# A down product by seven block products, a ring of nine result blocks, and a rearranged state stage

**Profiler page.** One profiled execution on the slowest core, in us unless ns is written; L12 is line 12 of the kernel. 1 busy time (PEld: TensorE's weight loads), 2 busy tenths in 40 slices (PEclk: granted clock), 3 DMA queues, 4 the chain that ended last, 5 costly groups with the idle time before them and its releaser, 6 DMA issues.

```text
span 1261.3 us, 16514 instructions; the slowest of 8 cores (1248.1 to 1261.3 us)
## 1 busy us (share of the span) xinstructions
PE 1152.7 (91%) x5312; PEld 528.8 (42%) x5312; DVE 666.2 (53%) x971; ACT 346.7 (27%) x508; POOL 332.6 (26%) x303
## 2 busy tenths in 40 slices
PE   6999895784679999999999999999999999999993
PEld 2444443341334444444444444444444444444441
DVE  3512484854454555544555544666445555445567
ACT  3422445153421222221222221243212222212224
POOL 0026262433113311233311233303333212333000
PEclk9999997987779999999999999999999999999997
DMA  8543423145756221022221175223222210222003
GB/s 257 140 131 122 134 68 134 34 173 153 215 154 173 51 51 33 19 51 51 51 51 28 24 217 118 51 49 136 51 51 50 51 33 19 51 51 51 1 1 133
DMA packets 34179, 107.50 MB, mean 85 GB/s; under 512 B 3120, under 2 KB 10288, under 8 KB 33968
## 3 DMA queue, kind: packets, MB, share of 16 engines
q1 hardware_dynamic: 23728, 68.69, 16.4%
q0 software_dynamic: 10368, 37.75, 16.2%
HBM read 120.06 MB, written 24.12 MB: 114 GB/s over the span
## 4 chain that ended last, share of the span: by engine, by line
PE 80%; DVE 8%; issue 4%; ACT 4%; DMA 3%; DVEq 0%; POOL 0%; SPq 0%; ACTq 0%; POOLq 0%
PE pp L352 43%; PE pp L298 25%; PE pp L197 10%; DMA xl_s<-sx_lo 2%; DVE rows L601 1%; DVE stat L605 1%; ACT rows L415 1%; DVE stat L744 1%; PE pp L232 1%; PE pp L243 1%; DVE acc L739 1%; DMA wlb_f<-wlb 1%; DVE st L587 1%; DVE x_lo L644 1%; DVE sx_lo L644 1%
## 5 line engine op out<-in xcount | busy, mean ns | idle before, releaser
L739 DVE SCALAR_TENSOR_TENSOR acc<-pp,acc 128x512 f32<-128x512 f32 x384 | 259.5, 688 | 213.7 <-PE pp L298 196.8
L298 PE MATMUL pp<-wd_o,h_hi 128*128 128x512 f16 x768 | 292.0, 380 | 21.4 <-DVE acc L739 19.4
L298 PE MATMUL pp<-wd_o,h_lo 128*128 128x512 f16 x768 | 292.1, 380 | 0.0
L352 PE MATMUL pp<-x_hi,wg_o 128*128 128x512 f16 x672 | 256.4, 382 | 15.1 <-DVE rows L601 12.9
L352 PE MATMUL pp<-x_lo,wg_o 128*128 128x512 bf16 x672 | 256.4, 382 | 0.0
L352 PE MATMUL pp<-x_hi,wu_o 128*128 128x512 f16 x672 | 255.9, 381 | 0.0
L352 PE MATMUL pp<-x_lo,wu_o 128*128 128x512 bf16 x672 | 255.5, 380 | 0.0
L856 POOL DMA_DIRECT2D wg_o<-wg x24 | 13.8, 574 | 448.9 <-PE pp L352 448.9
L298 PEld LDWEIGHTS pp<-wd_o,h_hi 128*128 128x128 f16 x768 | 75.3, 98 | 116.3 <-issue 27.2
L298 PEld LDWEIGHTS pp<-wd_o,h_lo 128*128 128x128 bf16 x768 | 75.2, 98 | 89.8 <-issue 0.6
L197 PE MATMUL pp<-u_hi,wlb_hi 128*128 128x512 bf16 x256 | 98.2, 384 | 14.0 <-ACT wlb_hi L442 11.3
(11 more groups left out here) (87 smaller groups left out, 1060.3 us busy)
## 6 DMA issues: line engine op xcount, KB each, us to landing
ut<-u_t SPq DMA_DIRECT2D x32, 512.0 KB, 5.0
wg_o<-wg POOLq DMA_DIRECT2D x24, 512.0 KB, 5.2
wu_o<-wu POOLq DMA_DIRECT2D x24, 512.0 KB, 7.6
wd_o<-wd POOLq DMA_DIRECT2D x24, 512.0 KB, 8.9
rows<-u_r SPq DMA_DIRECT2D x16, 512.0 KB, 7.2
x_s<-rows SPq DMA_DIRECT2D x16, 512.0 KB, 3.1
acc<-x_s SPq DMA_DIRECT2D x2, 4096.0 KB, 23.8
out<-acc SPq DMA_DIRECT2D x16, 512.0 KB, 6.3
```

The lines of the kernel that those rows point to most:

```text
L298: ins = e.matmul(bank(bk), ht[n % 2][:, s], wd_o[n % 3][:, w], start=(k == 0), stop=(k == 3))
L352: ins = e.matmul(two(bank(bk)), wt[:, w], xmov(lo, xi, dc), start=(i == 0 and k in (0, 1, 3)), stop=(i == 7 and k in (3, 5, 6)), skip_grou ...
L739: e.scalar_tensor_tensor(out=acc[m][:, c], in0=bank(bk), scalar=OF, in1=acc[m][:, c], op0=OP.mult, op1=OP.add).then_inc(dve_e, 1)
```

**Timings so far.**

| what | value |
|---|---|
| median of three runs | 1264.89 us |
| the profiled execution's own time | 1262.82 us |
| span of its slowest core (core 1) | 1261.3 us |
| TensorE busy | 1152.7 us, 91% |
| VectorE busy | 666.2 us, 53% |
| ScalarE busy | 346.7 us, 27% |
| GpSimd busy | 332.6 us, 26% |
| chain that ended last: TensorE, VectorE, ScalarE, DMA | 80%, 8%, 4%, 3% |

**Computes.**

```python
lam = sigmoid(u @ Wl.T + bl)              # u: (4, 4096, 1024), Wl: (256, 1024)
Bu  = u @ Wb.T
h_t = lam_t * h_{t-1} + Bu_t              # scan along the 4096 positions
y   = H @ Wc.T + u * Dp
x   = layernorm(u + y)
g, p = x @ (w_gate / 127).T, x @ (w_up / 127).T     # 3072 hidden
x   = layernorm(x + (silu(g) * p) @ (w_down / 127).T)
```

**Change tried.**

- The down product takes the blocks in pairs (2g, 2g+1) for the first 22. Of each block's hidden parts, VectorE makes four sums (`s1` to `s4`), and ScalarE and VectorE split seven operands into high and low parts in place of four. GpSimd makes four sums of the down weights (`down_sums`). A group of two blocks is 28 tiles of four matmuls, each added once by VectorE; some go on accumulating in their bank. The tiles run behind the steps of the two blocks that follow. Blocks 22 and 23 keep the old form (`down_last`).
- `h_hi`, `h_lo` have three slots, the down weights four. The accumulators are nine blocks of 128x1024 in a ring, loaded and stored one at a time, in place of two sets of eight.
- In the state stage all four output blocks of a tile stand together behind the first projection. The low parts of u are all made by VectorE. The first two row tiles have their own buffers. The last tile's output blocks stand in hidden block 0 behind steps 5, 7, 9 and 11, its transposes in block 1. The state's parts have one slot in place of two.
- The first loads of u are cut into 512 columns, each beside its part of the weights.

```diff
+NS = 22
-DN = (0, 0, 1, 1, 2, 1, 1, 2, 1, 1, 2, 1, 1, 2)
+DOWN = ((1, 2, True, (1, 0)), (2, 4, True, (0, 1)), (3, 5, False, (1, 1)), (6, 1, False, (1, 1)),
+        (4, 3, False, (0, 1)), (5, 0, True, (1, 0)), (0, 6, False, (0, 0)))
+DN = ((0, 0, 1, 1, 2, 1, 1, 2, 1, 1, 2, 1, 1, 2), (1, 2, 1, 1, 2, 1, 1, 2, 1, 0, 0, 0, 0, 0))
+DL = (0, 0, 0, 0, 0, 0, 0, 0, 0, 3, 3, 3, 3, 4)
+def made(n):
+    return 7 * min(n, NS) + 4 * max(0, n - NS)
+def tiles_of(n):
+    if n < NS:
+        return 28 * (n // 2 + 1)
+    return 14 * NS + 16 * (n - NS + 1)
...
+    acc = [at(f"acc{k}", AC + 4096 * k, 1024, F32) for k in range(9)]
...
@@ TensorE
                 proj(g, 0)
                 if t:
-                    y_block(t - 1, 0)
-                    y_block(t - 1, 1)
-                proj(g, 1)
-                if t:
-                    y_block(t - 1, 2)
-                    y_block(t - 1, 3)
-                proj(g, 2)
-                proj(g, 3)
+                    for b in range(4):
+                        y_block(t - 1, b, 2 + b % 2)
+                for c in range(1, 4):
+                    proj(g, c)
...
+            def down(g, i):
+                b, k = divmod(i, 7)
+                op, wb, first, _ = DOWN[k]
                 if i == 0:
+                    e.wait_ge(pool_d, 8 * (g + 1))
+                if b == 0:
+                    e.wait_ge(act_h, made(2 * g + 1) + op + 1)
+                    e.wait_ge(dve_l, made(2 * g + 1) + op + 1)
+                if g == 0 and i < 2:
+                    e.wait_ge(act_b, 16)
+                elif 28 * g + i >= 2:
+                    e.wait_ge(dve_e, 28 * g + i - 1)
+                m = 0
+                for n in (2 * g, 2 * g + 1):
+                    for ht in (h_hi, h_lo):
+                        ins = e.matmul(bank(6 + i % 2), ht[n % 3][:, op * 512 + b * P:op * 512 + (b + 1) * P],
+                                       wd_o[n % 4][:, wb * 512:(wb + 1) * 512],
+                                       start=(first and m == 0), stop=(m == 3),
+                                       skip_group_check=True)
+                        m += 1
                 ins.then_inc(pe_dn, 1)
...
+                    if n == 0 and s in (5, 7, 9, 11):
+                        y_block(3, (s - 5) // 2, 3)
+                    if n == 1 and s in (4, 5, 6, 7):
+                        tr(3, s - 4, 3)
+                    if n >= 2:
+                        for _ in range(DN[n % 2][s]):
+                            down(di // 28, di % 28)
                             di += 1
+                    if n == 2 * NQ - 1:
+                        for _ in range(DL[s]):
+                            e.wait_ge(dve_e, di + dl - 1)
+                            down_last(n - 1, dl, 6 + dl % 2)
+                            dl += 1
@@ VectorE
+            def s1(n):
+                e.wait_ge(dve_m, 4 * n + 3)
+                e.tensor_tensor(out=su[0], in0=sg[3], in1=sg[0], op=OP.add).then_inc(dve_s, 1)
+            def s3(n):
+                e.tensor_tensor(out=sg[3], in0=sg[2], in1=sg[3], op=OP.subtract).then_inc(dve_s, 1)
+            def s2(n):
+                e.wait_ge(dve_s, 4 * n + 1)
+                e.tensor_tensor(out=su[2], in0=su[0], in1=sg[2], op=OP.subtract).then_inc(dve_s, 1)
+            def s4(n):
+                e.wait_ge(dve_m, 4 * n + 4)
+                e.wait_ge(dve_s, 4 * n + 3)
+                e.tensor_tensor(out=su[1], in0=sg[1], in1=su[2], op=OP.subtract).then_inc(dve_s, 1)
...
+                    if n and p < NS:
                         if s == 0:
-                            mult(n - 1, 3)
+                            hid_lo(p, 3)
+                            hid_lo(p, 4)
+                            mult(p, 3)
+                            s4(p)
...
@@ GpSimd
-            def ul(g, k):
-                c = slice(k * 1024, (k + 1) * 1024)
-                e.wait_ge(act_uh, 4 * g + k + 1)
-                e.tensor_tensor(out=u_lo[g % 2][:, c], in0=ut[k], in1=u_hi[g % 2][:, c],
-                                op=OP.subtract).then_inc(pool_ul, 1)
...
+            def down_sums(n):
+                w = [wd_o[n % 4][:, k * 512:(k + 1) * 512] for k in range(7)]
+                e.wait_ge(ld_d[n % 4], 16 * (n // 4 + 1))
+                e.tensor_tensor(out=w[4], in0=w[3], in1=w[2], op=OP.subtract).then_inc(pool_d, 1)
+                e.wait_ge(pool_d, 4 * n + 1)
+                e.tensor_tensor(out=w[3], in0=w[1], in1=w[3], op=OP.subtract).then_inc(pool_d, 1)
+                e.tensor_tensor(out=w[5], in0=w[1], in1=w[4], op=OP.subtract).then_inc(pool_d, 1)
+                e.wait_ge(pool_d, 4 * n + 3)
+                e.tensor_tensor(out=w[6], in0=w[0], in1=w[5], op=OP.subtract).then_inc(pool_d, 1)
```

More of the change, by code:

```diff
@@ L62, in at @@
         return nc.alloc_sbuf_tensor_at(name, [P, cols], dt, offset=base + off).ap()
-    X0, R1, R2, R3 = 0, 57344, 57344 + 40960, 57344 + 40960 + 45056
-    SM = R3 + 67584
+    X0, GU = 0, 57344
+    H0 = GU + 28672
+    WD = H0 + 43008
+    AC = WD + 28672
+    WK = AC + 36864
+    SM = WK + 14336
     x_hi = at("x_hi", X0, 4 * 3584, F16)
     x_lo = at("x_lo", X0 + 28672, 4 * 3584, BF16)
+    wg_o = [at(f"wg_o{k}", GU + 14336 * k, 3584, F16) for k in range(2)]
+    wu_o = [at(f"wu_o{k}", GU + 14336 * k + 7168, 3584, F16) for k in range(2)]
@@ L70, in build_nc @@
+    wd_o = [at(f"wd_o{k}", WD + 7168 * k, 3584, F16) for k in range(4)]
+    h_hi = [at(f"h_hi{k}", H0 + 14336 * k, 3584, F16) for k in range(3)]
+    h_lo = [at(f"h_lo{k}", H0 + 14336 * k + 7168, 3584, BF16) for k in range(3)]
+    acc = [at(f"acc{k}", AC + 4096 * k, 1024, F32) for k in range(9)]
+    sg = [at(f"sg{k}", WK + 2048 * k, 512, F32) for k in range(4)]
+    su = [at(f"su{k}", WK + 8192 + 2048 * k, 512, F32) for k in range(3)]
     wlb_f = at("wlb_f", X0, 4096, F32)
     wc_f = at("wc_f", X0 + 16384, 2048, F32)
-    wg_o = [at(f"wg_o{k}", R1 + 14336 * k, 3584, F16) for k in range(2)]
@@ L74, in build_nc @@
[L74 to L102, removed]
@@ L103, in build_nc @@
-    sx_hi = at("sx_hi", R3 + 53248, 3584, F16)
-    sx_lo = at("sx_lo", R3 + 60416, 3584, BF16)
+    ut = [at(f"ut{k}", GU + 4096 * k, 1024, F32) for k in range(4)]
+    wlb_hi = at("wlb_hi", GU + 16384, 4096, BF16)
+    u_hi = [at(f"u_hi{k}", GU + 24576 + 16384 * k, 4096, BF16) for k in range(2)]
+    u_lo = [at(f"u_lo{k}", GU + 32768 + 16384 * k, 4096, BF16) for k in range(2)]
+    sx_hi = at("sx_hi", H0 + 28672, 3584, F16)
+    sx_lo = at("sx_lo", H0 + 35840, 3584, BF16)
+    wlb_lo = at("wlb_lo", WD, 4096, BF16)
@@ new lines, in build_nc @@
+    dp1 = at("dp1", WD + 8192, 1024, F32)
+    s_hi = at("s_hi", WD + 12288, 1024, BF16)
+    s_lo = at("s_lo", WD + 14336, 1024, BF16)
+    rows_w = [at(f"rows{k}", WD + 16384 + 4096 * k, 1024, F32) for k in range(3)]
+    rows_w.append(at("rows3", AC + 8192, 1024, F32))
+    rows_x = [at(f"rowx{k}", X0 + 43008 + 4096 * k, 1024, F32) for k in range(3)]
+    rows_x.append(at("rowx3", X0 + 24576, 1024, F32))
+    rows = [rows_w, rows_x, rows_w, rows_w]
+    wc_hi = at("wc_hi", AC, 2048, BF16)
+    wc_lo = at("wc_lo", AC + 4096, 2048, BF16)
@@ L106, in build_nc @@
+    b1 = [at(f"b1_{k}", AC + 12288 + 8192 * k, 1024, F32) for k in range(2)]
+    b2 = [at(f"b2_{k}", AC + 16384 + 8192 * k, 1024, F32) for k in range(2)]
+    tt = at("tt", AC + 28672, 2048, F32)
+    lam = [at("lam0", WK, 512, F32), at("lam1", WK + 10240, 512, F32)]
+    st_ = [[at("st0_0", WK + 2048, 512, F32), at("st0_1", WK + 6144, 512, F32)],
+           [at("st1_0", WK + 8192, 512, F32), at("st1_1", WK + 12288, 512, F32)]]
     id32 = at("id32", SM, 128, F32)
@@ L132, in build_nc @@
         ld_u = [sem(f"ld_u{k}") for k in range(4)]
+        ld_f = [sem(f"ld_f{k}") for k in range(8)]
         ld_wc, ld_dp, ld_bl = sem("ld_wc"), sem("ld_dp"), sem("ld_bl")
         ld_r = [sem(f"ld_r{k}") for k in range(4)]
+        ld_rx = [sem(f"ld_rx{k}") for k in range(4)]
         st_x = [sem(f"st_x{k}") for k in range(4)]
@@ L157, in build_nc @@
             sem("dve_st2"), sem("act_sd2"), sem("dve_nm2"), sem("act_o"))
-        st_o = sem("st_o")
+        st_o = [sem(f"st_o{k}") for k in range(9)]
         block = E(nc.Block())
@@ L183, in xmov, with dram_block, acc_of @@
             return v[:, :, dc // 2, op, dc % 2, :]
-        def pos_block(tblk):
-            half, b = divmod(tblk, 4)
-            return (b // 2) * 4 + half * 2 + b % 2
+        def dram_block(i):
+            return (i // 4) * 4 + (i % 2) * 2 + (i // 2) % 2
+        def acc_of(m, i):
+            return (8 * m + i) % 9
         @block.tensor
@@ L290, in down, with down_last @@
+            def down_last(n, i, bk):
+                tb, dh = divmod(i, 2)
+                half, b = divmod(tb, 4)
+                if i == 0:
+                    e.wait_ge(ld_d[n % 4], 16 * (n // 4 + 1))
+                    e.wait_ge(act_h, made(n) + 3)
+                    e.wait_ge(dve_l, made(n) + 3)
                 if i == 8:
-                    e.wait_ge(act_h, 4 * n + 4)
```

(246 more changed lines are left out.)

459 lines of the change are left out of this document (218 added, 241 removed).

**Forecast.** The prediction took TensorE to bound the kernel from about 375 us on, with TensorE waiting in the state stage before that. Its sum was 1264.9 - 37.9 - 30 + 6 = 1203 us; it predicted 1205 us, range 1186 to 1230.

**Effect.** The changed kernel takes 1222.02 us (median of 1212.43, 1219.77, 1224.27 and 1284.90 us) beside 1264.03 us before (median of four): 42 us off. Of those, the median span is 1255.4 us before (the eight cores of its profile) and 1207.4 us after (22 cores): 48 us off. The kernel before gave 1255.45 and 1255.6 us on such cores on the two chips that the experiments ran on, so their times are set against 1207.4 us, though the changed kernel itself was not run again there.

The account below looks back on a forecast made before the run.

Parts of the forecast that it names:

- 176 fewer matmuls: Down product, 22 of 24 hidden blocks: 56 matmuls in place of 64, on the path, 176 x 0.2153 = 37.9 us less.
- a shorter state stage: State and normalization stage: output blocks together ahead of three projections put rows and normalization under matmuls; 30 us gained.
- stalls on the adds: Down product: stalls where two banks wait for their VectorE adds, 6 us allowed.
- VectorE's 154 additional operations: Per block four sums and three more low-part subtractions; with 44 fewer adds, net 110 x 0.688 = 76 us, which fits.
- The strongest way to a slower kernel: All 154 new VectorE operations stand ahead of adds TensorE waits for: 106 us, giving 1303 us; chance of slower 0.06.
- the forecast wait: Earlier stage: TensorE waited 31.0 us for normalized rows, part of 61.0 us; rows and normalization would run under matmuls.
- I count half, 30 us, as gained: State stage: of 61.0 us of waits about half goes, as u's low parts, about 22 us, come to VectorE.
- the step: State stage: u's low parts, 16 subtractions, about 22 us, come to VectorE, which sets that chain.
- the matmul term: Down product: 176 fewer matmuls at 0.2153 us each, on the path, 37.9 us less.

**Why the prediction came close, and where its sum was off.**

The prediction took 60 us off the kernel before, from 1264.9 to 1205 us (range 1186 to 1230): 37.9 us for 176 fewer matmuls and 30 us for a shorter state stage, less 6 us for stalls on the adds, which sums to 1203. Measured were 1222.02 us at the slowest core, 42 us off, and 48 us off (1255.4 to 1207.4 us) on the cores with a mean granted clock of 0.96 or more, called cores at full clock here.

- **Fewer matmuls: right, and the main cause.** The down product of 22 hidden blocks takes 56 matmuls in place of 64 in a loop in which TensorE is busy throughout, 0.2153 us each. The kernel before, with 176 matmuls left out and nothing else changed, lost 36.3 us; the changed kernel with 176 put back took 37.7 us more. That is three quarters of the 48 us that the cores at full clock gained.
- **VectorE's 154 additional operations cost nothing in the loop: right.** It is busy 127 of 200 us there (the forecast came to 120 of 191), and TensorE still starts 928 matmuls in 200 us. The strongest way to a slower kernel, VectorE holding up the adds, did not happen. Of the 6 us allowed for it little was needed: from 380 us on TensorE waits 3.7 us for adds (core 7), most of it in the two blocks that keep the old form; before, it waited 2.3 us.
- **The state stage: the forecast wait went, but the gain was half of what was forecast.** "I count half, 30 us, as gained", or 24 us with the stalls: TensorE's waits fell by 10 us per core, from 81.7 to 71.7 us, and all that is not matmuls gave 11.8 us. The wait for normalized rows did fall, on core 1 from 31.0 to 6.0 us. Two pieces larger than the whole stand in it with opposite signs, each measured alone. With the output blocks two and two again the kernel took 14.6 us more. With GpSimd's row products of the last two tiles cut to one column it took 14.2 us less: in the changed stage four of them run back to back and keep a VectorE operation of 0.7 us for 9.8 us, and the transposes behind it wait 14.7 us. The same cut in the kernel before gave nothing on the cores at full clock and 2.8 us at the slowest core. So about as much as the grouping gained was given back in a new wait, though the grouping did not cause it: with the blocks two and two again the hold is still there, 9.76 us. If the two pieces add up, about 11 us of other gains remain. One of them shows in the waits: with the first loads cut, TensorE waits 10.3 us before its first projections in place of 14.0 (core 1). The rest, such as the row tiles with buffers of their own, was not taken apart.
- **What the step missed.** It priced operations at their length when alone. The prediction saw GpSimd's work moved to VectorE and took VectorE's load for what sets the stage. It did not ask what GpSimd does at the same time. With 12 of the 16 low-part subtractions of u back on GpSimd the kernel took 1206.35 us beside 1207.4: 14.7 us of VectorE's work more or less made no difference, and in that run the row products hold VectorE at another place, in an operation of 2.27 us that takes 9.92.
- **The slowest core.** Of the 18 us by which the forecast gain was too large, about 12 are those on the cores at full clock (60 forecast, 48 measured), most of it in the state stage. The other 6 come from the slowest core: it lay 8.6 us above the cores at full clock before (1264.03 and 1255.4 us) and lies 14.6 us above them now. In three of the four runs of the changed kernel it was a core granted about 0.95 or less; the prediction had no term for that. That its 1205 us lies close to the 1207.4 us of the cores at full clock is chance: it was reckoned for the slowest core, and 60 us off 1255.4 would be 1195. The chance of a faster kernel, 0.91, rested on the matmul term, and that held.

**What to carry to other kernels.**

In a stretch in which TensorE is busy throughout, matmuls removed are worth their number times the distance between two of them, and that can be proved cheaply from both sides: leave as many out of the old kernel, put as many back into the new. When work is moved between VectorE and GpSimd, or the order around them is changed, look in the timeline for a VectorE operation with two sources in SBUF that is many times its usual length, and see what GpSimd ran in that time: a busy share does not show it. A run of GpSimd operations issued back to back belongs where the chain that TensorE waits for does not pass such an operation: here that was worth 14.2 us of 1207.4.

**What the hardware showed that was not expected.**

**One VectorE operation was held through four GpSimd operations in a row.** At 179 us an operation of 0.69 us took 9.80 us, until the last of four row products of GpSimd had ended. At 248 us, in the same execution, four such products took 11.51 us, and VectorE's four operations got through, one beside each, at 2.65 to 2.84 us instead of 0.69 (core 7):

```profile
249.54 2.65 DVE L742 TENSOR_TENSOR tt<-b 128x512 f32<-128x512 f32 x1
252.12 2.84 DVE L743 TENSOR_TENSOR tt<-b,b 128x512 f32<-128x512 f32 x1
254.88 2.83 DVE L745 TENSOR_TENSOR tt<-b,tt 128x512 f32<-128x512 f32 x1
257.81 2.65 DVE L747 TENSOR_TENSOR tt<-b,tt 128x512 f32<-128x512 f32 x1
...
248.40 11.51 POOL L1052 TENSOR_TENSOR rows<-rows,dp 128x1024 f32<-128x1024 f32 x4 [11.34 <-DMA rows<-u_r]
```

The Trainium skill, "SBUF — State Buffer", section "Who interferes with whom", says that a VectorE instruction with two SBUF inputs contends with a GpSimd instruction that reads SBUF. The same page of the Trainium skill, section "Summary: rules for kernel authors", says that the second one to issue fully blocks until the first finishes. Both stretches look like a block and not like a share: an operation of 0.69 us is held for about one product (9.27 / 4 = 2.3 us) or for all of them. But at 179 us the loser lost to four instructions, not to one, and with u's low parts back on GpSimd it lost to the rest of the products and to two weight sums behind them. What decides whether it gets in between two of them no run here shows.

**The granted clock can stay low while TensorE is busy.** From 380 to 400 us TensorE is busy throughout on core 5 and on core 1 of the same execution, after stages with similar waits (64.6 and 72.1 us over the execution). This is core 5, then core 1:

```profile
380.00:400.00 20.00, 20.00 (x78) 8.27 (x76) 13.44 (x21) 5.61 (x10) 0.00 (x0) 0.81 0.00 0
...
380.00:400.00 20.00, 20.00 (x95) 9.06 (x93) 15.82 (x24) 4.51 (x8) 6.63 (x8) 1.00 0.44 80
```

Core 1 has the full 2.4 GHz and 95 matmuls; core 5 has 0.81, between the two levels of 1.2 and 2.4 GHz, and 78 matmuls. It had the full clock again from 414 us to the end of the loop, and 928 matmuls from 500 to 700 us, with TensorE busy throughout as before. On this core the kernel took 1222.7 us, on core 1 1205.0 us. Of the same die, cores 6 and 7 had 1.00 from 380 to 400 us and core 4 had 0.81; why, no run here shows.
